# Node sum and router product on a bank of the products with V; the projections alternate strictly over their two banks

**Profile.** One profiled execution on the slowest core, in us unless ns is written; L12 is line 12 of the kernel. 1 busy time (PEld: TensorE's weight loads), 2 busy tenths in 40 slices (PEclk: granted clock), 3 DMA queues, 4 the chain that ended last, 5 costly groups with the idle time before them and its releaser, 6 DMA issues.

```text
span 2373.7 us, 48551 instructions
## 1 busy us (share of the span) xinstructions
PE 2191.6 (92%) x14496; PEld 1704.6 (72%) x14496; DVE 1677.4 (71%) x4296; ACT 1638.1 (69%) x3876; POOL 1747.5 (74%) x3196
## 2 busy tenths in 40 slices
PE   5789999999999999999999999999999999998864
PEld 3557677777777777777777777777777777776653
DVE  4676868677676867767685867767686776867568
ACT  3676777676676767677676767767676766767357
POOL 3778878787777878777787878777787877777224
PEclk8889999999999999999999999999999999999987
DMA  5897574756657484665657475665747566564877
GB/s 178 270 289 222 156 228 135 252 150 185 192 159 222 140 259 133 201 189 178 194 151 244 139 234 157 193 195 154 227 141 254 140 186 197 175 198 143 319 279 288
DMA packets 212900, 471.60 MB, mean 199 GB/s; under 512 B 40800, under 2 KB 48992, under 8 KB 205856
## 3 DMA queue, kind: packets, MB, share of 16 engines
q1 hardware_dynamic: 211872, 467.45, 63.9%
q10 hardware_dynamic: 768, 1.05, 0.2%
HBM read 269.11 MB, written 65.01 MB: 141 GB/s over the span
## 4 chain that ended last, share of the span: by engine, by line
PE 69%; POOL 10%; DVE 9%; issue 4%; SPq 3%; DMA 2%; ACT 2%; ACTq 0%; POOLq 0%; DVEq 0%
PE t_bank L392 14%; PE p_bank L292 12%; PE p_bank L293 12%; PE p_bank L294 12%; PE o_bank L411 9%; PE s_bank L370 7%; POOL fold L785 5%; POOL fold L787 3%; POOL fold L792 2%; SPq L816 2%; DVE xt L645 1%; DMA qk_w<-qk_split 1%; DVE att L591 1%; PE o_bank L402 1%; DVE sup L645 0%
## 5 line engine op out<-in xcount | busy, mean ns | idle before, releaser
L785 POOL TENSOR_TENSOR fold<-att 128x256 f32<-128x256 f32 x1024 | 766.2, 748 | 348.0 <-DVE nmax L591 248.8
L591 DVE CUSTOM_DVE_ANT_0 att<-s_bank,adj_t 128x512 f32<-128x512 f32 x1024 | 693.7, 683 | 362.2 <-PE s_bank L370 361.6
L485 ACT ACTIVATE att<-att,nmax 128x512 f32<-128x512 f32 x1024 | 738.5, 722 | 165.3 <-POOL fold L785 158.8
L551 ACT ACTIVATE pt<-t_bank 128x512 f32<-128x512 f32 x832 | 490.6, 596 | 367.6 <-PE o_bank L411 252.5
L392 PEld LDWEIGHTS t_bank<-ident,att 128*128 128x128 f32 x4096 | 503.4, 142 | 192.4 <-issue 66.7
L392 PE MATMUL t_bank<-ident,att 128*128 128x128 f32 x4096 | 630.4, 277 | 11.7 <-ACT pt L551 7.0
L787 POOL TENSOR_TENSOR fold<-fold 128x128 f32<-128x128 f32 x1024 | 501.3, 490 | 80.3
L370 PE MATMUL s_bank<-k_stack,q_stack 128*128 128x512 f32 x1024 | 498.0, 487 | 62.7 <-DVE nmax L591 51.5
L792 POOL TENSOR_TENSOR fold<-fold 128x64 f32<-128x64 f32 x1024 | 356.5, 348 | 80.2
L370 PEld LDWEIGHTS s_bank<-k_stack,q_stack 128*128 128x128 f32 x1024 | 197.9, 193 | 82.0 <-DVE nmax L591 57.5
L411 PE MATMUL o_bank<-pt,v 128*32 128x256 f32 x4096 | 248.0, 383 | 3.6 <-issue 2.7
(11 more groups left out here) (371 smaller groups left out, 3689.8 us busy)
## 6 DMA issues: line engine op xcount, KB each, us to landing
q_stack<-qk_t SPq DMA_DIRECT2D x1024, 64.0 KB, 3.5
k_stack<-qk_t SPq DMA_DIRECT2D x1008, 64.0 KB, 2.0
qk_w<-qk_split SPq DMA_DIRECT2D x121, 512.0 KB, 5.3
slot_a<-expert_split SPq DMA_DIRECT2D x16, 2048.0 KB, 8.0
slot_b<-vo_split SPq DMA_DIRECT2D x15, 2048.0 KB, 7.8
slot_a<-vo_split SPq DMA_DIRECT2D x15, 2048.0 KB, 9.5
stage<-in_xT SPq DMA_DIRECT2D x16, 1024.0 KB, 5.7
adj_t<-in_adj SPq DMA_DIRECT2D x64, 256.0 KB, 7.9
```

The costliest lines, as they stand in the source:

```text
L485: eng.activation(att[:, u % 4, j, :], att[:, u % 4, j, :], ACT.Exp, bias=nmax[:, u % 4, j:j + 1], scale=-1.0, accum_out=rsum[:, u % 4, j:j ...
L551: eng.activation(pt[:, j, :, (u % 2) * P:(u % 2 + 1) * P], t_bank[r % 2][:, :].rearrange("p (m n) -> p m n", m=NT), ACT.Copy).then_inc(act ...
L591: eng.tensor_tensor_reduce(out=att[:, u % 4, j, :], in0=s_bank[r % 2][:, :], in1=adj_t[:, t, :], scale=-2.0, scalar=3.0e38, op0=ALU.add, o ...
L785: eng.tensor_tensor(fold1[:, :], a[:, 0:256], a[:, 256:512], ALU.add).then_inc(pool_fold1, 1)
```

**Old kernel.**

- time, median of 3 runs (lowest, highest): 2375.71 us (2373.45, 2376.99)
- span of the profiled execution: 2373.7 us, mean granted TensorE clock 0.969
- TensorE (PE) busy: 2191.6 us, 92%
- VectorE (DVE) busy: 1677.4 us, 71%
- ScalarE (ACT) busy: 1638.1 us, 69%
- GpSimd (POOL) busy: 1747.5 us, 74%
- chain that ended last, by engine: PE 69%, POOL 10%, DVE 9%, issue 4%, SyncE's queue 3%, DMA 2%, ACT 2%

**Reference program.**

```python
# layer 0, for each graph
a = einsum('bhnd,bhmd->bhnm', q, k) * scale + 2 * adj
p = softmax(a)                      # a row that is all zero gives zeros
o = einsum('bhnm,bhmd->bhnd', p, v) @ Wo.T
x = layernorm(x + o)
# layer 1
scores = x.mean(axis=1) @ router_w + router_b      # node sum, router product
W = expert_w[argmax(scores)]
out = adj @ (x @ W)                 # the kernel mixes first: (adj @ x) @ W
y = relu(batchnorm over the graphs of an expert(out))
x = layernorm(x + y)
```

**Patch.** The node sum and the router product no longer take a p_bank; they take the first o_bank. For this the sum waits until the products with V of the pair before on that bank (pair 2) have been read, and the products with V of the pair after (pair 4, in unit 10) wait until the first VectorE step of the routing has read the router product. The remaining 24 tasks take the two p_banks in strict turn.

```diff
-        bank_of = {}
-        for k, t in enumerate(TASKS):
-            bank_of[t] = k % 2
-        assert len(TASKS) % 2 == 0
+        in_p_bank = [t for t in TASKS if t[0] not in ("sum-", "route-")]
+        bank_of = {t: k % 2 for k, t in enumerate(in_p_bank)}
+        assert len(in_p_bank) % 2 == 0
...
-        order = TASKS
+        order = in_p_bank
...
         def bank_at(b, task):
...
+            if task[0] in ("sum-", "route-"):
+                return o_bank[0]
             return p_bank[bank_of[task]]
...
         def pe_chunk(eng, b, task, c, kind, kind_before):
...
-            elif c == 0:
+            elif c == 0 and name == "sum-":
+                wait(eng, dve_scaled, b, PAIRS, 3 if kind[2] else 0)
+            elif c == 0 and name != "route-":
                 wait_bank(eng, b, task, kind, kind_before)
...
-        def pe_pv(eng, b, pair):
+        def pe_pv(eng, b, pair, routed):
 
             g, bank = (pair % PAIRS) // 2, o_bank[pair % 2]
+            if routed:
+                wait(eng, dve_route, b, 4, 1 - 4)
             wait(eng, dve_scaled, b, PAIRS, pair - 1)
...
         def pe_slot(eng, b, u, kind, kind_before):
...
-                    pe_pv(eng, b, u // 2 - 1)
+                    pe_pv(eng, b, u // 2 - 1, u == 10 and has_prev)
```

**Estimate beforehand.** The prediction took the kernel as bound by TensorE, busy 92% of the span, where the change acts. Removing 14.7 us of waits, with about 2 us coming back, gave 12.7 us: 2375.7 to 2363 us, range 2357 to 2372.

**Effect.** New time over old: 0.9941, so faster.

The changed kernel takes 2360.67 us (median of 5 runs, 2360.51 to 2364.07) against 2375.71 us before (median of 5 runs, 2373.45 to 2380.33): a ratio of 0.9941, 95% interval 0.9929 to 0.9953, or 15 us less. The profiled execution took 2360.54 us, its span is 2358.7 us at a mean granted clock of 0.969, as before.

What follows compares the result with a forecast made beforehand.

Steps and rivals of the forecast that it cites:

- The wait of 14.7 us: TensorE before the second adj @ x, waiting for VectorE's low part of sup: 15 waits, 0.98 us each, should go.
- What is won there reaches the end: Behind the second adj @ x: products start 0.9 us earlier, and VectorE, idle 1.46 us until TensorE delivers, passes it on.
- The new wait of the products with V: Fifth product with V, on the router's first VectorE step: costs little, margin 0.16 us, in some graphs none.
- About 2 us come back: Loss set against the 14.7 us removed: about 2 us through the two new waits and the scores' waits.
- 0.1 to 0.2 us a graph at the node sum: Sum's new wait on VectorE, before x1's last two subtractions: allowed 0.1 to 0.2 us, part disappearing in the logits wait.
- The sum of 15 x 0.98 us less about 2 us: Whole kernel: 14.7 us removed, about 2 us back, net 12.7 us, from 2375.7 to 2363 us.
- The way to a slower kernel: Router's late VectorE chain holds the 32 products with V for 2 us: 15 us added, 2391 us; slower 0.04.

**Why the prediction was right, and where a term was off.**

The main cause of the 15 us is one wait. Before, the first two of the four products adj @ x of a graph followed each other on one PSUM bank, with only the tiny router product between them, and TensorE stood idle about 1 us in each of 15 graphs until ScalarE and VectorE had emptied it (14.7 us in its list of waits). With that wait alone put back into the changed kernel, all banks left as they are, it took 2374.48 us where the changed kernel takes 2360.67, a ratio to the kernel before of 1.0000 (0.9990 to 1.0009): all of the gain gone. With the move of the sum and the router product alone it took 2375.71 us, a ratio of 1.0003 (0.9994 to 1.0013): no gain from it.

- The wait of 14.7 us goes when the large products alternate strictly over their two banks: this held. The time from the router product to the second adj @ x fell from 1.32 to 0.31 us a graph. The Trainium skill, page "PSUM — Partial Sum Buffer", section "Summary: rules for kernel authors", advises a different bank for a matmul while PSUM is being read, with semaphores by bank. The trace agrees: on the other bank the product runs from 679.07 to 679.57 us without a wait, while VectorE reads the first one's bank from 679.29 us on.
- What is won there reaches the end, because VectorE waits for TensorE behind it: this held. Its idle time before the scores' logits, behind the products with V, fell from 1.46 to 0.54 us in the graph looked at, and 0.92 of the 1.01 us stayed in the length of a graph.
- The new wait of the products with V, on VectorE's first step of the routing, costs little: this held. The stretch that it closes went from 2.86 to 2.90 us in the mean; TensorE's list has it once, with 0.4 us, in the one graph where that stretch got longer (2.86 to 3.40 us).
- About 2 us come back, with 0.1 to 0.2 us a graph at the node sum, which now waits for the products with V to be read: this term was mis-sized. The sum's wait is there (2.7 us in all), yet the time from the graph's first product with V's weights to the router product was 83.47 us before and 83.46 after. The sum's wait only takes the place of one for the logits that followed, whose total fell by 8.7 us without being a gain. The prediction had counted on a part of this and not on all. What came back over the graphs 1 to 14 is 14 x (1.01 - 0.92) = 1.3 us: about 0.04 us a graph in the stretch of the point above, and 0.05 us behind it (48.41 to 48.46 us).
- The sum of 15 x 0.98 us less about 2 us gave 12.7 us; 15.0 us were measured. The interval of the measured ratio stands for 11.2 to 16.9 us, so the runs do not resolve this distance. In the two profiled executions graphs 1 to 14 make 12.9 us, and graph 15, the last with attention, 2.15 us up to its transposes. The idle time of the wait does not explain all of the latter: it was 1.56 us there in the kernel before, and products behind it ran at a lower clock. With the wait put back, graph 15 waited 0.73 us at the same place, kept its clock, and took 0.65 us more than in the changed kernel (86.03 against 85.38 us). So how much of the distance from 12.7 to 15.0 us is the change's own stays open.
- The way to a slower kernel, VectorE's routing steps so late that they hold the products with V by 2 us in most graphs, did not come about: 0.04 us a graph in the mean.

**What to carry to other kernels.**

Where two accumulations follow each other with little in between, look at the bank of each rather than at the list of tasks: a tiny task that takes a turn in the alternation can put two large neighbours on one bank, and the price stands in the list of waits, once per iteration. A fall in another row of that list is not a gain by itself; cut an iteration at a few marks in both traces and see which stretch got shorter. And a part of a change that measures as nothing alone can be the condition for the part that pays: try each part without the other before you drop one. Here the tiny tasks' move cost and brought nothing that the runs resolve, and the alternation without it made the kernel 4.4% slower than before (2479.61 us).

**What the runs showed of the hardware that was not expected.**

A wait of TensorE can cost more than its idle time, when a lower clock follows it; the length of the wait alone does not say whether one does. In the kernel before, 0.89 us of idling in the graph looked at left the clock at 1.00. In graph 15 the same wait was 1.56 us. The timeline there (start us, us, idle time before in brackets), and the granted clock ahead of it, behind it (the second of these rows lies within the first) and later:

```profile
2175.18 0.39 PE L294 MATMUL p_bank<-slot_b,x 128*128 128x512 f32 x1
...
2178.10 0.72 PE L292 MATMUL p_bank<-slot_b,x1t 128*128 128x512 f32 x1 [1.56 <-DVE sup L645]
2178.62 0.63 PE L293 MATMUL p_bank<-slot_b,x1t 128*128 128x512 f32 x1
...
2182.33 0.39 PE L294 MATMUL p_bank<-slot_b,x 128*128 128x512 f32 x1
```

```profile
2172.00:2176.00 4.00, 4.00 (x25) 3.37 (x23) 3.25 (x10) 2.87 (x7) 3.33 (x7) 1.00 0.05 17
2178.10:2182.50 4.40, 4.40 (x14) 3.55 (x15) 4.19 (x14) 1.36 (x4) 3.56 (x8) 0.61 0.03 6
2178.30:2181.50 3.20, 3.20 (x10) 2.61 (x11) 2.99 (x12) 1.16 (x4) 2.63 (x6) 0.50 0.04 8
2183.00:2190.00 7.00, 6.69 (x60) 4.73 (x57) 3.78 (x11) 5.07 (x12) 3.88 (x9) 1.00 0.91 346
```

The mean granted clock of 4.4 us behind the wait was 0.61, and a product took 0.63 us where it took 0.39 us before and after. With strict alternation but the two small tasks left on the banks of the large ones (2479.61 us), where the idle times were 2.70 and 2.19 us, it was 0.50 in stretches behind each, in the graph looked at; the two waits add up to 4.9 us a graph, and the graph was 8.15 us longer than in the changed kernel (143.28 against 135.13 us), so some 3.2 us a graph came on top of the idling. The Trainium skill, page "TensorE: Matmul & The Clock Gate", section "What's actually happening", has two levels of this clock, 1.2 and 2.4 GHz, granted by how busy the engine has been; the 0.50 and 1.00 of these stretches agree with it, and 0.61 is a mean over a stretch that holds both, as the row at 0.50 within it shows.

Waits about as long left the clock at 1.00 elsewhere. In graph 6 of the kernel before, TensorE had been as busy ahead of the wait as in graph 15 (4.00 of 4.00 us), and waited 1.44 us:

```profile
955.63 0.50 PE L292 MATMUL p_bank<-slot_b,x1t 128*128 128x512 f32 x1 [1.44 <-DVE sup L645]
```

```profile
955.63:960.00 4.37, 4.37 (x40) 3.24 (x44) 4.16 (x13) 1.35 (x4) 3.56 (x8) 1.00 0.64 169
```

With the wait put back it was 1.52 us in that graph, and the clock behind it again 1.00; and with strict alternation but the small tasks left on the large ones' banks, where the second of the two waits was 2.2 us in every graph, the clock fell behind it in graphs 3 to 14 and stayed at 1.00 in graphs 1, 2 and 15. What decides between the two stays open here.
